# Layer 2's one-hots on GpSimd, and every fourth tile's products summed as high part and rest

## The edit

The one-hots of layer 2 are made by GpSimd, two tiles behind its gathers, in place of VectorE. In every fourth tile (k % 4 == 3) y0 is multiplied into product columns 128 to 639 by VectorE; ScalarE rounds these 512 columns to float32r as the high part (`prod_hi`), GpSimd subtracts it for the rest (`prod_lo`), and TensorE sums both with the plain one-hot in two single-pass matmuls in place of one float32 matmul. ScalarE makes three scaled one-hots for these tiles in place of four, and counts one semaphore step for each tile in place of four.

```diff
@@ -240,6 +240,8 @@
         dot = [sb(f"dot{k}", [P, P], F32, s2) for k in range(2)]
         oh2 = wbuf[:, 4096:4096 + H8 * P].rearrange("p (k n) -> p k n", k=H8)
         scaled = [sb(f"scaled{k}", [P, 4, P], F32, s2) for k in range(4)]
+        oh2_r = [sb(f"oh2_r{k}", [P, P], F32R, s2) for k in range(2)]
+        prod_hi, prod_lo = last_hi, last_lo
         s2.close()
 
         s2d = ExitStack()
@@ -515,8 +517,50 @@
             pool.wait_ge(sem("L1_h2"), 16)
             pool.memset(wbuf[:, 0:768], 0.0).then_inc(sem("s_wz"), 1)
             pool.memset(acc[:, :], 0.0).then_inc(sem("s_az"), 1)
+            def onehot2(turn, j):
+
+                h, k = divmod(j, H8)
+                T = turn * U + j
+                wait(pool, sem("L2_seg"), T - H8 + 1)
+                gate(pool)
+                pool.tensor_scalar(oh2_r[k // 4][:, :] if k % 4 == 3 else oh2[:, k, :], iota[:, 0:P],
+                                   slot2[:, h, k, C_LOC:C_LOC + 1], None, ALU.is_equal).then_inc(sem("L2_oh"), 1)
+
+            def rest2(turn, j):
+
+                if j % 4 != 3:
+                    return
+                pool.wait_ge(sem("L2_phi"), turn * 4 + j // 4 + 1)
+                gate(pool)
+                pool.tensor_tensor(prod_lo[:, :], prod[3][:, 1:5, :].rearrange("p a c -> p (a c)"), prod_hi[:, :], ALU.subtract)\
+                    .then_inc(sem("L2_rest"), 1)
+
+            def edges2(i):
+                for j in range(U):
+                    h, k = divmod(j, H8)
+                    T = i * U + j
+                    pool.wait_ge(sem("L2_idx"), i * 2 + h + 1)
+                    wait(pool, sem("L2_prod"), T - H8 + 1)
+                    gate(pool)
+                    pool.wait_ge(sem("L1_st1"), 16 * (NT // 2))
+                    pool.indirect_dma_start(gath[k][:, :], None, table[1],
+                                            bass.IndirectOffsetOnAxis(ap=idx[:, h, k:k + 1], axis=0))\
+                        .then_inc(sem(f"gath{k}"), 16)
+                    if j >= H8:
+                        rest2(i, j - H8)
+                    elif not isinstance(i, int) or i > 0:
+                        rest2(i - 1, j + H8)
+                    if j >= 2:
+                        onehot2(i, j - 2)
+                    elif not isinstance(i, int) or i > 0:
+                        onehot2(i - 1, U + j - 2)
+
             pool.wait_ge(sem("L1_st0"), 16 * (NT // 2))
-            gather(2, table[1], "L1_st1", 16 * (NT // 2), "prod")
+            turns(pool, TURNS, edges2)
+            onehot2(TURNS - 1, U - 2)
+            onehot2(TURNS - 1, U - 1)
+            for j in range(H8, U):
+                rest2(TURNS - 1, j)
 
             pool.wait_ge(sem("L2_hs"), 1)
             pool.memset(seen[:, :, :].bitcast(F32), 0.0).then_inc(sem("s_az"), 1)
@@ -842,6 +886,8 @@
 
                 wait(act, sem("L2_prod"), (H - 1) * H8)
                 gate(act)
+                wait(act, sem("L2_oh"), (H - 1) * H8)
+                gate(act)
                 nc.scalar.activation(slot2[:, h], small[:, bass.ds(H * H8, H8), :], ACT.Copy)
                 nc.scalar.activation(idx[:, h], small[:, bass.ds(H * H8, H8), C_SRC], ACT.Copy).then_inc(sem("L2_idx"), 1)
 
@@ -858,9 +904,21 @@
                 nc.scalar.activation(dot[j % 2][:, :], gath[k][:, P:2 * P], ACT.Copy, scale=y[:, 1:2]).then_inc(sem("L2_dot"), 1)
                 act.wait_ge(sem("L2_oh"), T + 1)
                 wait(act, sem("L2_seg"), T - 3)
-                for m in range(4):
-                    nc.scalar.activation(scaled[j % 4][:, m, :], oh2[:, k, :], ACT.Copy, scale=y[:, m:m + 1])\
-                        .then_inc(sem("L2_ohy"), 1)
+                ends = oh2_r[k // 4][:, :].bitcast(F32) if k % 4 == 3 else oh2[:, k, :]
+                for m in range(1 if k % 4 == 3 else 0, 4):
+                    ins = nc.scalar.activation(scaled[j % 4][:, m, :], ends, ACT.Copy, scale=y[:, m:m + 1])
+                ins.then_inc(sem("L2_ohy"), 1)
+
+            def high2(i, jj):
+
+                at_t = ahead(i, jj, U, TURNS)
+                if at_t is None or at_t[1] % 4 != 3:
+                    return
+                turn, j, T = at_t
+                act.wait_ge(sem("L2_prod"), T + 1)
+                wait(act, sem("L2_seg"), T - 3)
+                nc.scalar.activation(prod_hi[:, :], prod[3][:, 1:5, :].rearrange("p a c -> p (a c)"), ACT.Copy)\
+                    .then_inc(sem("L2_phi"), 1)
 
             slots2(0, 0)
             for H in range(HALVES0, HALVES):
@@ -869,12 +927,14 @@
                     hidden(late, H, k)
             for T in range(3):
                 scaled2(0, T)
+            act.wait_ge(sem("mlp_st"), 64 * HALVES)
 
             def edges2(i):
                 for j in range(U):
                     if j % H8 == 0:
                         slots2(i, j // H8 + 1)
                     scaled2(i, j + 3)
+                    high2(i, j + 1)
 
             turns(act, TURNS, edges2)
 
@@ -1254,17 +1314,23 @@
                 for j in range(U):
                     T = i * U + j
                     weights2(i, j + 2)
-                    pe.wait_ge(sem("L2_ohy"), T * 4 + 4)
+                    pe.wait_ge(sem("L2_ohy"), T + 1)
                     pe.wait_ge(sem("L2_prod"), T + 1)
                     if j % 2 == 0:
                         wait(pe, sem("L2_acc"), i * 8 + j // 2 - 1)
                     first, last, b = j % 2 == 0, j % 2 == 1, j // 2 % 2
-                    q, o = prod[j % 4], scaled[j % 4]
-                    nc.tensor.matmul(bank[b][:, :], o[:, 0, :], q[:, 1:5, :], start=first, stop=last)
+                    q, o, ends = prod[j % 4], scaled[j % 4], oh2[:, j % H8, :]
+                    if j % 4 == 3:
+                        pe.wait_ge(sem("L2_rest"), i * 4 + j // 4 + 1)
+                        ends = oh2_r[j % H8 // 4][:, :].bitcast(F32)
+                        nc.tensor.matmul(bank[b][:, :], oh2_r[j % H8 // 4][:, :], prod_hi[:, :], start=False, stop=False)
+                        nc.tensor.matmul(bank[b][:, :], oh2_r[j % H8 // 4][:, :], prod_lo[:, :], start=False, stop=True)
+                    else:
+                        nc.tensor.matmul(bank[b][:, :], o[:, 0, :], q[:, 1:5, :], start=first, stop=last)
                     for m in range(3):
                         nc.tensor.matmul(bank[2 + b][:, P * m:P * m + P], o[:, 1 + m, :], q[:, 0, :],
                                          start=first and m == 0, stop=False, skip_group_check=True)
-                    nc.tensor.matmul(bank[2 + b][:, 3 * P:4 * P], oh2[:, j % H8, :], q[:, 5, :], start=False, stop=last,
+                    nc.tensor.matmul(bank[2 + b][:, 3 * P:4 * P], ends, q[:, 5, :], start=False, stop=last,
                                      skip_group_check=True).then_inc(sem("L2_seg"), 1)
 
             turns(pe, TURNS, edges2)
@@ -1672,17 +1738,6 @@
             dve.wait_ge(sem("s_az"), 1)
             dve.wait_ge(sem("x_norm"), 2 * NT)
 
-            def onehot2(i, jj):
-                at_t = ahead(i, jj, U, TURNS)
-                if at_t is None:
-                    return
-                turn, j, T = at_t
-                h, k = divmod(j, H8)
-                dve.wait_ge(sem("L2_idx"), turn * 2 + h + 1)
-                wait(dve, sem("L2_seg"), T - H8 + 1)
-                v.tensor_scalar(oh2[:, k, :], iota[:, 0:P], slot2[:, h, k, C_LOC:C_LOC + 1], None, ALU.is_equal)\
-                    .then_inc(sem("L2_oh"), 1)
-
             def products2(i, jj):
                 at_t = ahead(i, jj, U, TURNS)
                 if at_t is None:
@@ -1695,12 +1750,21 @@
                 v.scalar_tensor_tensor(t[:, :], s[:, 2 * P:3 * P], y[:, C_Y + 2:C_Y + 3], t[:, :], ALU.mult, ALU.add)\
                     .then_inc(sem("L2_t"), 1)
                 dve.wait_ge(sem("L2_w"), T + 1)
-                v.tensor_tensor(q[:, 0:2, :], w[:, 0:2 * P].rearrange("p (a c) -> p a c", a=2), expand(s[:, 0:P], 1, 2), ALU.mult)
+                y0 = y[:, C_Y:C_Y + 1]
+                if k % 4 == 3:
+                    v.tensor_tensor(q[:, 0, :], w[:, 0:P], s[:, 0:P], ALU.mult)
+                    v.scalar_tensor_tensor(q[:, 1, :], w[:, P:2 * P], y0, s[:, 0:P], ALU.mult, ALU.mult)
+                else:
+                    v.tensor_tensor(q[:, 0:2, :], w[:, 0:2 * P].rearrange("p (a c) -> p a c", a=2), expand(s[:, 0:P], 1, 2), ALU.mult)
                 dve.wait_ge(sem("L2_t"), T * 2 + 1)
                 v.scalar_tensor_tensor(t[:, :], s[:, 3 * P:4 * P], y[:, C_Y + 3:C_Y + 4], t[:, :], ALU.mult, ALU.add)\
                     .then_inc(sem("L2_t"), 1)
-                v.tensor_tensor(q[:, 2:5, :], expand(w[:, 2 * P:3 * P], 1, 3),
-                                s[:, P:4 * P].rearrange("p (m c) -> p m c", m=3), ALU.mult)
+                if k % 4 == 3:
+                    v.scalar_tensor_tensor(q[:, 2:5, :], s[:, P:4 * P].rearrange("p (m c) -> p m c", m=3), y0,
+                                           expand(w[:, 2 * P:3 * P], 1, 3), ALU.mult, ALU.mult)
```

(6 more changed lines are left out.)

## The computation

```python
h = edge_feats
for W in (W_mlp1, W_mlp2, W_mlp3):
    h = SILU_2MOM * silu(h @ W / sqrt(W.shape[0]))
tpw = h @ W_mlp4 / sqrt(W_mlp4.shape[0])
w1, w2, w3, w4 = split(tpw, 4, axis=-1)            # 128 columns each
s0, s1 = x0[sender], x1[sender]                    # 128, and 128 x 3
y0, y1 = edge_attrs[:, 0:1], edge_attrs[:, 1:4]
p1 = w1 * s0 * y0
p2 = (w2 * s0)[:, :, None] * y1[:, None, :]
p3 = w3[:, :, None] * s1 * y0[:, None, :]
p4 = w4 * einsum("eum,em->eu", s1, y1) / sqrt(3)
msg0 = segment_sum(concatenate([p1, p4], -1), receiver)
msg1 = segment_sum(concatenate([p2, p3], 1), receiver)
```

## Where the time went without the edit

| what | before |
|---|---|
| span | 2738.9 us |
| TensorE busy in the span | 2394.9 us (87%) |
| VectorE busy | 2075.4 us (76%) |
| GpSimd busy | 1456.3 us (53%) |
| ScalarE busy | 1303.6 us (48%) |
| layer 2's product matmuls, first to last start | 1528.9 to 2200.8 us |
| chain of waits, 1802.35 to 1804.57, TensorE's pieces for one tile | L1247 0.24, L1248 0.23, L1263 0.86, L1265 0.67, L1267 0.22 us |
| ScalarE idle until a product was ready (L858) | 198.1 us in 159 waits |
| GpSimd idle until a product was ready (L495) | 141.5 us in 71 waits |

### Its profile

How to read it: one execution, slowest core, us unless ns; L and a number is a source line. 1 busy time by engine, 2 the same in 40 slices (tenths; PEclk the granted TensorE clock), 3 DMA queues, 4 the chain that set the end, 5 groups by cost and what they waited for, 6 DMA issues and landing times.

```text
span 2738.9 us, 49593 instructions
## 1 busy us (share of the span) xinstructions
PE 2394.9 (87%) x9340; PEld 1422.9 (52%) x9340; DVE 2075.4 (76%) x5557; ACT 1303.6 (48%) x3440; POOL 1456.3 (53%) x1443
## 2 busy tenths in 40 slices
PE   1977729999949999989997899999999986999987
PEld 0566614444426666644445577777777772333333
DVE  7599928888789999952116799999999974666648
ACT  1588823333256566542317566666666660011005
POOL 4777777777667666620002444444444316777742
PEclk9999969999979999999997899999999998999999
DMA  8422258888857777740001544444454416777761
GB/s 313 116 60 64 61 160 287 287 290 290 251 183 220 219 217 217 211 79 0 0 0 69 154 140 140 140 142 135 142 144 135 126 57 212 207 203 207 207 114 62
DMA packets 222539, 428.78 MB, mean 157 GB/s; under 512 B 100368, under 2 KB 102032, under 8 KB 222352
## 3 DMA queue, kind: packets, MB, share of 16 engines
q0 software_dynamic: 99072, 308.37, 39.8%
q1 hardware_dynamic: 117184, 109.56, 12.3%
q10 hardware_dynamic: 6224, 10.20, 1.1%
HBM read 363.65 MB, written 62.13 MB: 155 GB/s over the span
## 4 chain that ended last, share of the span: by engine, by line
PE 59%; DVE 8%; DMA 7%; issue 5%; ACT 2%; POOL 2%; DVEq 2%; SPq 0%; POOLq 0%; ACTq 0%
PE bank L1263 9%; PE bank L1083 8%; PE bank L1265 7%; PE bank L1089 6%; DMA gath<-nodes,idx 5%; PE bank L1182 4%; PE bank L1169 4%; PE bank L1150 4%; PE bank L1247 3%; PE bank L1248 2%; PE bank L1267 2%; PE bank L1060 2%; DVE msg L1583 2%; PE bank L1325 2%; PE bank L1124 1%
## 5 line engine op out<-in xcount | busy, mean ns | idle before, releaser
L495 POOL DMA_INDIRECT gath<-nodes,idx x864 | 851.1, 985 | 668.1 <-issue 225.4
L862 ACT ACTIVATE scaled<-wbuf,slot 128x128 f32<-128x128 f32 x1152 | 364.2, 387 | 2.0 <-DVE wbuf L1683 1.7
L1089 PE MATMUL bank<-gath,wbuf 128*128 128x512 f32 x576 | 294.4, 618 | 52.1 <-DVE wbuf L1482 26.4
L482 POOL DMA_INDIRECT slots_by_dst<-stage_d,drow x256 | 273.9, 1070 | 115.8 <-issue 78.6
L1265 PEld LDWEIGHTS bank<-prod,scaled 128*128 128x128 f32 x1728 | 238.1, 191 | 138.8 <-issue 138.8
L495 POOL DMA_INDIRECT gath<-projected,idx x272 | 260.1, 956 | 85.3 <-issue 57.3
L1263 PE MATMUL bank<-prod,scaled 128*128 128x512 f32 x576 | 294.6, 593 | 0.0
L1083 PE MATMUL bank<-gath,small 128*128 128x512 f32 x544 | 261.8, 600 | 11.1 <-DVE small L1479 5.2
L1499 DVE TENSOR_TENSOR acc<-acc,bank 128x512 f32 x272 | 186.9, 687 | 95.0 <-PE bank L1083 81.2
L1265 PE MATMUL bank<-prod,scaled 128*128 128x128 f32 x1728 | 239.5, 275 | 0.0
L1150 PE MATMUL bank<-msg,oh 128*128 128x512 f32 x432 | 220.5, 592 | 0.5 <-ACT msg L711 0.5
(11 more groups left out here) (243 smaller groups left out, 4777.6 us busy)
## 6 DMA issues: line engine op xcount, KB each, us to landing
acc<-slots_by_dst SPq DMA_DIRECT2D x70, 320.0 KB, 4.7
last_parts<-hidden SPq DMA_DIRECT2D x36, 512.0 KB, 4.5
gath<-nodes,idx POOLq DMA_INDIRECT x864, 3.7
slots_by_dst<-pad_d SPq DMA_DIRECT2D x1, 11520.0 KB, 35.5
hidden<-last_hi SPq DMA_DIRECT2D x72, 128.0 KB
hidden<-last_lo SPq DMA_DIRECT2D x72, 128.0 KB
stage_d<-in_edge_attr SPq DMA_DIRECT2D x32, 256.0 KB
nodes<-gath SPq DMA_DIRECT2D x32, 256.0 KB, 2.0
```

Source lines behind the costliest of these rows:

```text
L482: pool.indirect_dma_start(slots_d, bass.IndirectOffsetOnAxis(ap=drow[:, h, k:k + 1], axis=0), stage_d[:, h, k, :], None).then_inc(sem(f"s_ ...
L495: pool.indirect_dma_start(gath[k][:, :], None, source, bass.IndirectOffsetOnAxis(ap=idx[:, h, k:k + 1], axis=0))\
L862: nc.scalar.activation(scaled[j % 4][:, m, :], oh2[:, k, :], ACT.Copy, scale=y[:, m:m + 1])\
L1089: nc.tensor.matmul(bank[j // 2 % 4][:, :], oh[:, k, :], gath[k][:, :], start=j % 2 == 0, stop=j % 2 == 1)\
```

## Forecast, written ahead of the run

The prediction took a latency loop through every fourth tile to replace full engines as the bound: 9.85 us per four tiles, 0.48 more, 35 us over 72 groups, plus 5 us of stretching. It forecast 2,783 us, between 2,735 and 2,830.

## Measured

New time over old: 1.0426, so slower.

The kernel with the change took 2859.46 us (median of 4 runs, 2855.53 to 2860.26), against 2742.5 us for the kernel before beside it: a ratio of 1.0426, 95% interval 1.0414 to 1.0439. It is 117 us slower. The prediction had 2,783 us and at most 2,830.

What follows compares the result with a forecast made beforehand.

Steps and rivals of the forecast that it cites:

- the special tile's wait would close a loop: Layer 2's edge loop: TensorE's wait for the split tile's rest delays VectorE's additions and next products, 0.48 us more per four tiles.
- The loop's length: Layer 2's edge loop, one split tile's matmuls to the next's: additions, products, scaling, high part, subtraction, matmuls and handoffs, 9.7 us.
- the waits at the loop's turns: Layer 2's edge loop: 0.13 us per four tiles that the old rate also carries, making 9.7 into 9.85.
- scaling of J+6 ahead of the high part: ScalarE in layer 2: reaches J+4's high part only after all of J+6's scaling, 0.31 + 1.27 us.
- matmuls of J+4, to their end: TensorE in layer 2: the split tile's matmuls after the subtraction, 0.24 + 0.23 + 0.67 + 0.22 = 1.36 us.
- The term for handovers and instruction tails: Between engines in layer 2's loop: five handoffs at about 0.1 us, plus instruction tails, give 0.6 us.
- GpSimd's arithmetic beside VectorE's may stretch either a little, say 5 us in all: Layer 2's edge loop: GpSimd and VectorE arithmetic running side by side may lengthen each other, about 5 us in total.
- GpSimd itself keeps up: GpSimd in layer 2: four gathers, four one-hots and one subtraction per four tiles take under 8 us.
- Work alone would then allow 8.6 to 8.7 us: VectorE and TensorE in layer 2: without waits, 8.6 to 8.7 us per four tiles, 48 to 55 us less overall.
- The other side: Layer 2: products run further ahead of TensorE, the tail hides, removed VectorE work decides; about 2,698 us; chance of faster 0.2.

## Afterwards

### Why the prediction was wrong

The main cause of the measured loss: in every fourth tile, the special tile whose products are split into high part and rest, the matmuls wait for a chain of three engines (product on VectorE, high part on ScalarE, rest on GpSimd), and VectorE's additions and next products wait for those matmuls. With TensorE taking high part and rest of the special tile before, which leaves every operation in place and takes that wait away, the kernel took 2774.17 us, 1.0111 of before, where the change took 2859.46, 1.0426. That is 1.25 of the 1.70 us lost per four tiles (two of the four buffers of scaled one-hots lay elsewhere in that run; what that does by itself is not shown). With the wait gone VectorE sets the rate, busy 197.59 of 200 us, and it needs 0.45 us more than before: 0.78 less for the one-hots, 1.02 more because GpSimd's arithmetic holds two of its additions, 0.19 more for the split product.

**That VectorE and TensorE were both full before, and that the special tile's wait would close a loop: right.** After the change neither is full (180.56 and 167.35 of 200 us), and TensorE waits 1.9 us for the rest at each special tile. With the split alone, one-hots on VectorE, the kernel took 2855.53 us, 1.0433 of before: the loss needs only the split.

**The loop's length, 9.7 us per four tiles (9.85 with the waits at the loop's turns): mis-sized, and this is the step that failed.** It measured 11.0. The loop runs from the matmuls of one special tile, J, to those of the next, J+4. Its parts in the trace of the kernel after, as means over 70 rounds, each part from where the one before it ends:

| part of the loop | estimate us | measured us |
|---|---|---|
| two additions of tile J | 1.19 | 1.28 |
| products J+3 | 1.52 | 1.81 |
| products J+4, split, to their end | 1.6 | 1.85 |
| scaling of J+6 ahead of the high part | 1.58 | 1.48 |
| high part | 0.63 | 0.61 |
| subtraction | 1.27 | 1.27 |
| matmuls of J+4, to their end | 1.36 | 1.73 |
| handovers: TensorE to additions, to ScalarE, to GpSimd, to TensorE | 0.6 with the tails | 0.45 + 0.10 + 0.33 + 0.06 |
| sum | 9.7 | 11.0 |

The term for handovers and instruction tails was half of what it had to be, 0.6 where about 1.15 was measured. The handovers take 0.71 in the median, 0.39 of it from the matmuls' end to the additions' start; the last matmul adds 0.26 until it ends, where the estimate stopped at its issue, and the last operation of the split product adds 0.18 in the same way. Even the shortest round took 10.17 us. The other 0.8 falls in some rounds only. The subtraction waits 0.18 us in the median but up to 2.3 when GpSimd is in a gather (0.15 in the mean); the wait at the loop's turn, 0.7 us once in 16 tiles, is 0.17; products J+3 and J+4 are held for 0.17 by GpSimd's arithmetic and wait 0.08 for TensorE's weights; half clock adds 0.11 to the matmuls. The scaling was 0.10 shorter than estimated.

**"GpSimd's arithmetic beside VectorE's may stretch either a little, say 5 us in all": wrong in size.** Where GpSimd subtracts and makes one-hots and nothing waits for the rest, VectorE's two scaled additions average 559 and 369 ns, against 357 and 354 before; from start to start that is 1.02 us per four tiles, 73 us of VectorE's time over 72 groups. In the change itself it was not the main cause: 0.94 us per four tiles fell on the two tiles right behind the special tile's products, after which VectorE still waited 0.72 us on average for TensorE, and only 0.17 fell in the loop. The Trainium skill, SBUF — State Buffer, section Who interferes with whom, states that a VectorE instruction with two SBUF inputs contends with a GpSimd instruction that reads SBUF, and that the pair of ports they share is an exclusive lock. The trace agrees for the subtraction: the first addition with two SBUF tensors ran up to 1,976 ns, all 70 additions over 0.6 us ended 0.14 to 0.16 us behind a subtraction, and the product with one tensor in PSUM ran 540 to 552 ns throughout. Where no subtraction ran beside it, no addition lasted over 0.57 us, though GpSimd's one-hots of 0.64 us read SBUF too.

**"GpSimd itself keeps up": right on average, wrong for the order.** It was busy 142.68 of 200 us. But with ScalarE's high part moved ahead of its scaling, the subtraction started 1.75 us after it on average, in the timeline behind a one-hot and a gather, and the kernel took 2872.12 us; with the subtraction also moved ahead of its gather it took 2798.94.

**"Work alone would then allow 8.6 to 8.7 us": too low with both halves.** With only the one-hots moved and no split the kernel reached 8.97, with TensorE full, and 2712.33 us, 0.9910 of before. Both halves without the wait reached 9.80.

**The other side, about 2,698 us if products run further ahead and the tail hides: it did not happen.** Even with the wait removed the kernel was slower than before.

TensorE's clock was not in the sum. In the kernel after it fell from full to half, 2.4 to 1.2 GHz, for short stretches behind TensorE's waits for the rest; all fifteen of these stretches between 1600 and 2300 us began within 2 us behind the end of such a wait of 2.05 us or more, though not every long wait was followed by one. The mean granted clock was 0.96 to 0.97 in the windows from 1600 to 2150 us, 1.00 before and 1.00 when the wait was removed. A mean of 0.96 is half clock in 8% of the time, at most 8 of 200 us of work, so at most 0.44 of the 11.05 us per four; where TensorE would have waited otherwise it cost nothing. No run parts the 1.25 us into clock and wait; in the loop's own matmuls the half clock adds only the 0.11 named above.

### What to carry to other kernels

When two engines are full and a change adds a serial step to one tile in four, walk the whole loop, queue by queue, and count the handovers and the time from the last issue to its end for each engine: additions, the products behind them, what stands ahead of the new step on each engine, and how many tiles of slack the buffers give. A saved 0.4 us matmul is worth nothing against a wait of 1.9 us. Moving work from a full VectorE to GpSimd pays for small operations (here 25 us for 288 one-hots), and is undone where a long GpSimd operation meets VectorE operations with both tensors in SBUF while VectorE is full: look at the longest duration of such a line, not at its median, and at whether VectorE waits right behind it anyway.

### What was not expected of the hardware

- One 1.27 us subtraction on GpSimd made a 0.34 us VectorE operation last up to 1.98 us in the kernel after, and 2.17 us with the high part moved ahead. Both had begun in the gather ahead of the subtraction, so they were held from before the subtraction's own start in the trace. Where the subtraction was already running, it was at most 1.41 us in the kernel after.
- The 128x128 one-hot that takes VectorE 0.29 us takes GpSimd 0.64; with all one-hots on GpSimd and no subtraction, VectorE's two additions were longer by only 37 and 24 ns on average.
- After a wait of 2.39 us TensorE's granted clock was 0.61 over the next 2.83 us, and six records of 128 columns took 1.44 us where they take 0.83.
